# Carried keys of a local attention: written by ScalarE out of PSUM in place of by GpSimd out of SBUF

### What is the reference?

```python
# 16 heads of 64, windows of 32 tokens, 2048 tokens
q = l2norm(q) * qs; k = l2norm(k) * ksc          # then rotary tables on q and k
def look(t):                                     # each window sees itself and the one before
    p = pad(t, one window of zeros in front)
    return concatenate([p[:, :, :nw], p[:, :, 1:]], axis=3)
bk2, bv2 = look(bk), look(bv)
sim  = einsum('bhwie,bhwje->bhwij', bq, bk2) * 8.0
sim  = where(mask, -max, sim)
attn = softmax(sim, -1)
out  = einsum('bhwij,bhwje->bhwie', attn, bv2)
```

### What does the change do?

GpSimd's write of the carried keys goes away. ScalarE gets a second instruction right behind its copy of the turned queries and keys: it reads the last 32 columns of both key parts out of the same PSUM bank, scales them by `carry_f`, and writes them to the unit four ahead. TensorE's next turning waits for it too. ScalarE's copy waits for the scores of four units back in place of six, and no longer for the carried keys of six back.

```diff
@@ gpsimd
-                if live(LAG_S + 1):
-                    m = (j - LAG_S - 1) % 8
-                    pool.wait_ge(z["s_ready"], done(LAG_S + 1))
-                    nc.gpsimd.tensor_tensor(qkt[:, (m + UT) % 8, 2:4, 0:WIN], qkt[:, m, 2:4, P:KEYS],
-                                            carry_f[:, 0:1].unsqueeze(2).to_broadcast([P, 2, WIN]), ALU.mult).then_inc(z["k_carried"], 1)
@@ tensor
                     if had(LAG_T, 1):
                         pe.wait_ge(z["tr_read"], done(LAG_T, 1))
+                        pe.wait_ge(z["k_carried"], done(LAG_T, 1))
@@ scalar
                     act.wait_ge(z["tr_ready"], done(LAG_T))
-                    if had(LAG_T, 6):
-                        act.wait_ge(z["s_ready"], done(LAG_T, 6))
-                        act.wait_ge(z["k_carried"], done(LAG_T, 6))
+                    if had(LAG_T, 4):
+                        act.wait_ge(z["s_ready"], done(LAG_T, 4))
                     nc.scalar.copy(qkt[:, n, :, WIN:KEYS], ps[:, 4, :].rearrange("p (a t) -> p a t", t=P)).then_inc(z["tr_read"], 1)
+                    nc.scalar.activation(qkt[:, (n + UT) % 8, 2:4, 0:WIN], ps[:, 4, :].rearrange("p (a t) -> p a t", t=P)[:, 2:4, P - WIN:P], ACT.Copy,
+                                         scale=carry_f[:, 0:1]).then_inc(z["k_carried"], 1)
```

### What does the profiler show before the change?

One profiled execution on the slowest core, in us unless ns is written; L12 is line 12 of the kernel. 1 busy time (PEld: TensorE's weight loads), 2 busy tenths in 40 slices (PEclk: granted clock), 3 DMA queues, 4 the chain that ended last, 5 costly groups with the idle time before them and its releaser, 6 DMA issues. The chain is left out here.

```text
span 5065.6 us, 141545 instructions
## 1 busy us (share of the span) xinstructions
PE 4828.9 (95%) x46192; PEld 3060.8 (60%) x46192; DVE 3798.8 (75%) x8349; ACT 3584.9 (71%) x10731; POOL 3573.6 (71%) x4474
## 2 busy tenths in 40 slices
PE   7999999999999998799999997999999999999997
PEld 4666666666666665344444444666666666666664
DVE  5888888788888786276666636888878788788885
ACT  4888888888888886123333335888888888888885
POOL 6988888888889885221222108888888888888884
PEclk8999999999999998599999988999999999999998
DMA  2122121221212211100000002122122221222211
GB/s 76 47 57 54 44 62 49 55 56 43 62 48 54 56 45 32 20 1 5 3 3 3 3 1 75 45 58 53 46 61 49 56 54 44 61 50 56 54 43 33
DMA packets 296784, 217.40 MB, mean 43 GB/s; under 512 B 81996, under 2 KB 293576, under 8 KB 295112
## 3 DMA queue, kind: packets, MB, share of 16 engines
q1 hardware_dynamic: 296008, 207.74, 16.3%
HBM read 40.83 MB, written 1.05 MB: 8 GB/s over the span
## 5 line engine op out<-in xcount | busy, mean ns | idle before, releaser
L541 POOL TENSOR_TENSOR inv<-ssm,neg_half 128x8 f32<-128x8 f32 x768 | 1365.4, 1778 | 118.5 <-DVE ssm L860 55.0
L555 POOL TENSOR_TENSOR rot<-t 128x256 f32<-128x256 f32 x1536 | 1123.3, 751 | 331.9 <-DVE t L849 263.2
L732 ACT ACTIVATE prob<-ps,nmx,inv 128x96 f32<-128x96 f32 x3072 | 1288.2, 434 | 55.0 <-DVE nmx L846 43.3
L628 PE MATMUL ps<-w_qkv,xs 128*128 128x512 f32 x1536 | 874.5, 652 | 58.6 <-issue 28.9
L835 DVE TENSOR_REDUCE mx<-ps 128x4 f32<-128x384 f32 x768 | 424.8, 553 | 375.9 <-PE ps L655 373.5
L1384 ACT ACTIVATE ptl<-ps_l 128x1024 f32<-128x1024 f32 (+1 forms) x288 | 280.0, 977 | 546.9 <-PE ps_l L1249 444.4
L732 ACT ACTIVATION_READ_ACCUMULATOR prob<-ps,nmx,inv 128x1 f32 x3072 | 632.5, 206 | 0.0
L725 ACT COPY vt<-ps 128x256 f32<-128x256 f32 x768 | 286.3, 373 | 465.9 <-PE ps L666 454.6
L819 DVE TENSOR_TENSOR t<-ps,tab_s 128x256 f32<-128x256 f32 x1536 | 573.8, 413 | 38.3 <-issue 31.1
L827 DVE TENSOR_TENSOR prob<-prob,rec 128x384 f32<-128x384 f32 x768 | 562.8, 733 | 26.4
L716 ACT ACTIVATE sq<-ps 128x512 f32<-128x512 f32 x768 | 472.7, 616 | 109.3 <-PE ps L628 107.9
(11 more groups left out here) (188 smaller groups left out, 8047.6 us busy)
## 6 DMA issues: line engine op xcount, KB each, us to landing
vs<-vt SPq DMA_DIRECT2D x768, 96.0 KB, 2.2
vs<-vt SPq DMA_DIRECT2D x768, 64.0 KB, 2.0
vs<-vt SPq DMA_DIRECT2D x768, 32.0 KB, 1.8
xs<-x_a SPq DMA_DIRECT2D x384, 32.0 KB, 1.9
w_qkv<-in_L_ffn_Wqkv SPq DMA_DIRECT2D x48, 256.0 KB, 3.9
w_qkv<-in_L_ffn_Wqkv SPq DMA_DIRECT2D x48, 128.0 KB, 3.1
w_o<-in_L_ffn_Wo SPq DMA_DIRECT2D x12, 512.0 KB, 4.4
w<-in_L_ffn_W SPq DMA_DIRECT2D x12, 341.0 KB
```

The lines of the kernel that those rows point to most:

```text
L541: nc.gpsimd.tensor_tensor(inv[:, n % 4], ssm[:, n % 2], neg_half[:, 0:2 * HU], ALU.pow).then_inc(z["inv_ready"], 1)
L555: nc.gpsimd.tensor_tensor(rot[:, n % 4, half[w]], t1[:, n % 2, half[w]], t2[:, n % 2, half[w]], ALU.add).then_inc(z["rotated_" + w], 1)
L628: pe.matmul(ps[:, j % 2, :], xs[:, j // UT % 2, :], w_qkv[:, 0:2, u * 256:(u + 1) * 256], start=True, stop=True).then_inc(z["qk_ready"], 1)
L732: e = nc.scalar.activation(prob[:, n % 2, h, :], scores[:, h % 2, h // 2, :], ACT.Exp, scale=inv[:, n % 4, h:h + 1], bias=nmx[:, n % 2, h: ...
```

### How fast was the old version?

| | |
|---|---|
| time, median of 3 runs | 5066.45 us (5065.05 to 5066.81) |
| profiled execution, span | 5065.6 us |
| TensorE matmul busy | 4828.9 us, 95% |
| VectorE busy | 3798.8 us, 75% |
| ScalarE busy | 3584.9 us, 71% |
| GpSimd busy | 3573.6 us, 71% |
| carried keys on GpSimd (line 545), 128x64 | 768 times, median 290 ns, 283 to 620 |
| copy of turned queries and keys on ScalarE (line 741), 128x512 | 768 times, mean 595 ns |

### What happened to the run time?

Change in run time: +0.24%.

The changed kernel takes 5076.5 us (median of 7 runs, 5072.2 to 5083.1) against 5065.1 us before (7 runs, 5061.3 to 5066.8): the ratio is 1.0024, 95% interval 1.0014 to 1.0035. It is slower by about 11 us.

What follows compares the result with a forecast made beforehand. The prediction took TensorE, busy 393 of 400 us, to set the pace. 190 units losing 0.1 us, or 19 us, with nothing back from GpSimd's relief, gave 5085 us, 0.4% slower; range 5055 to 5120 us.

Steps and rivals of the forecast that it cites:

- That TensorE sets the pace and a delay on ScalarE reaches it: Window stack: TensorE busy 393 of 400 us; in light slots a ScalarE delay reaches exps, next scores and v matmul.
- The price of the instruction: One more ScalarE copy of 64 columns per unit, 768 in all: about 0.2 us each, perhaps 0.15 us not overlapped.
- Where it is paid: In slots without feed-forward matmuls, where ScalarE is at its edge: 190 units losing 0.1 us, or 19 us.
- The share of slots in which ScalarE waits: ScalarE waits for the v matmul 115 times in about 215 units, so roughly half the units absorb the extra instruction.
- That GpSimd's relief returns nothing on the path: Dropping GpSimd's 0.29 us copy gains nothing, as TensorE was not seen waiting for it; at most 7 us in 400.
- the strongest way to the other side: Light slots: without GpSimd's copy VectorE delivers maxima and weights earlier; 20 us off gives 5046 us; chance of faster 0.17.

### Why was the prediction right, and where it was not?

The forecast was 5085 us, 0.4% slower; measured were 5076.5 us, 0.24% slower. The main cause is that ScalarE's new instruction delays the stretch around each Gelu of the feed-forward: 0.41 us in each of 48 places, 20 us, while GpSimd, rid of its write of the carried keys, returns 12 us elsewhere. That the number came close is in part luck: one term stood in the wrong place, and another was put at nothing.

- **That TensorE sets the pace and a delay on ScalarE reaches it:** right as a path. The forecast expected ScalarE to hold TensorE back through the exps and through the copy of the output, on which the v matmul waits. Both are what the trace shows in the slot behind the Gelu, in equal parts: with the new instruction moved behind the copy of the output the slot behind the Gelu took 5.86 us, in place of 6.07 with the change and 5.66 before, and the kernel 5063.9 us.
- **The price of the instruction:** too low. A copy of 256 columns takes 0.37 us, so 0.2 us was taken for 64, of which 0.15 us not overlapped. It lasts 0.35 us, but overlaps the next copy, which starts 0.21 us after it: that is its price on ScalarE.
- **Where it is paid:** wrong. The forecast took 190 units of light slots, those without feed-forward matmuls, at 0.1 us each, because in one of them the first exp started before ScalarE's copy of v had quite ended. Those slots lose at most 0.02 us. In the one read, the exps start 0.03 us behind the end of VectorE's negated maxima and 0.32 us behind the start of the copy of v, where 0.27 us is the usual distance when nothing else holds them: they waited for VectorE, and ScalarE had 0.05 us to spare. It is paid in 48 places, at the Gelu, with 0.41 us each: there two table loads of 1.28 us and 1.48 us of Gelu make ScalarE late, and the next slot is still catching up. With a square in place of the Gelu, which needs no table load, the same change made the kernel faster, 5022.7 against 5029.9 us. The product of two wrong factors, 19 us, came out close to the 20 us that this side costs, by luck. The share of slots in which ScalarE waits was a little off too: the forecast set 115 waits in 1000 us against 215 units, but the trace has 196 units there, as the window stacks fill the time to about 2000 us and from about 3070 us, and not only to 1700 and from 2980 us.
- **That GpSimd's relief returns nothing on the path:** wrong; this is the term of the sum that failed. It returns 12 us: with the carried keys written by nobody the kernel takes 5053.7 us against 5065.6 us, and with GpSimd's product put back into the changed kernel the gain is gone. The forecast saw no wait of TensorE that GpSimd's work could shorten. The list of waits before had one: TensorE's weight loads waited for VectorE's weights of the attention, 9.9 us in 36 places in 1000 us, which is three in each group of 16 slots; the one in slot 6 went from 0.34 to 0.16 us. GpSimd stood behind it unnamed, since the delay is inside VectorE's instructions: in that slot the clamp of 8 numbers lasts 0.58 us where it has to outlast a GpSimd product, and 0.17 us is its time where none is in its way. The forecast named GpSimd's hold on VectorE as the strongest way to the other side, with 20 us, but left it out of the sum.
- **What stays open:** with the carried keys on ScalarE and GpSimd's product kept as well, the kernel takes 5099.1 us, 34 us above the kernel before, where ScalarE's cost alone (20 us at the Gelu and 3 us in two slots beside) led to expect 23 us. One more slot of 16 gets 0.08 us longer on average there, in the groups counted all of it in one place of a layer; the trace points to VectorE's weights coming late in the slot ahead, which no run tested. The small losses of two slots beside, 3 us together, were not followed either, and in the two traces the slots behind the Gelu in the first group of a layer differ less than the 0.41 us by which the 20 us was scaled.

### What carries over to other kernels?

When many kinds of slot alternate, measure how long each kind lasts on the engine that sets the pace, before and after: an 11 us result was 20 us lost in one slot of 16 and 12 us won in two others, and averages over the engines show neither. An engine that is idle for a sixth of the time, as ScalarE was, is still the limit next to its table loads, so an instruction that moves onto it should stand behind whatever the pace-setting engine waits for: here that order took 5063.9 us in place of 5076.5 us. And a wait for one engine can hide another: TensorE's wait was put down to VectorE, which was itself slowed inside its instructions by GpSimd. Compare the durations of one instruction, short against long, before calling a relief worthless.

### What did the runs show of the hardware that was not expected?

VectorE's clamp of 8 numbers takes 0.166 us at its shortest. Of its 768 executions in the kernel before, 493 took over 0.2 us, and 9 of 10 of those end between 22 and 26 ns behind the end of a GpSimd instruction, nearly always one of the rotation's (worked out from the starts and durations in the trace). The small instruction thus waits, while counted as busy, for a GpSimd product to end. The Trainium skill states in "SBUF — State Buffer", section "SBUF: two separate sides", that VectorE with two SBUF inputs and a GpSimd instruction that reads SBUF exclude each other for the whole instruction. The clamp and the product are of these kinds and the ends in the trace agree. For GpSimd's power instruction of the inverse norms, which reads SBUF too and lasts 1.78 us, the trace differs: 103 clamps ran wholly inside one and took 0.166 to 0.170 us, so there the two don't exclude each other. No run here separates that port from other causes.

The new ScalarE instruction of 64 columns with its factor in SBUF lasts 0.348 us (median). The Trainium skill, "ScalarE: Activation LUTs", section "What ACT_TABLE_LOAD costs", gives about 280 + 0.833 ns for each column with one such operand, an estimate of 0.333 us here; the trace is within 0.015 us of it.
